# Byte-wide node numbers, tables without GpSimd, and an unrolled edge count in a four-layer graph network

**Trace summary.** How to read it: one execution, slowest core, us unless ns; L and a number is a source line. 1 busy time by engine, 2 the same in 40 slices (tenths; PEclk the granted TensorE clock), 3 DMA queues, 4 the chain that set the end, 5 groups by cost and what they waited for, 6 DMA issues and landing times. The chain is left out here.

```text
span 3673.6 us, 54623 instructions
## 1 busy us (share of the span) xinstructions
PE 2662.6 (72%) x12797; PEld 1590.1 (43%) x12798; DVE 2399.8 (65%) x10977; ACT 1019.0 (28%) x2293; POOL 946.8 (26%) x958
## 2 busy tenths in 40 slices
PE   3666398256888888529974588888862798498988
PEld 1444286123444444316662344444441566244544
DVE  4545565577888888854477788888887445523323
ACT  0656495032000000105532200000010454233333
POOL 0000000045666666300003566666640000000000
PEclk8888798677999999759996799999995999798989
DMA  0000320024889889325532389989850654400000
GB/s 22 0 0 0 125 113 5 11 81 158 282 278 285 281 283 285 123 50 151 150 77 69 116 275 286 284 277 286 279 183 0 167 150 111 191 32 3 12 22 18
DMA packets 396199, 507.05 MB, mean 138 GB/s; under 512 B 29059, under 2 KB 331908, under 8 KB 394532
## 3 DMA queue, kind: packets, MB, share of 16 engines
q0 software_dynamic: 66560, 274.39, 22.5%
q1 hardware_dynamic: 329380, 229.61, 21.7%
HBM read 409.28 MB, written 94.61 MB: 137 GB/s over the span
## 5 line engine op out<-in xcount | busy, mean ns | idle before, releaser
L897 POOL DMA_INDIRECT rows<-row_table,idx x832 | 793.0, 953 | 487.5 <-DVE rows L985 281.2
L942 PE MATMUL z_ps<-xr,hot_ta 128*128 x2496 | 701.9, 391 | 224.7 <-DVE rows L985 154.2
L953 PE MATMUL z_ps<-rows,ident 128*128 128x256 f32 x1664 | 579.8, 431 | 5.3 <-issue 3.8
L1986 PE MATMUL dense_ps<-cnt,h 128*128 128x512 f32 (+1 forms) x1050 | 417.3, 555 | 87.4 <-ACT cnt L1944 83.7
L942 PEld LDWEIGHTS z_ps<-xr,hot_ta 128*128 128x128 bf16 x2496 | 246.6, 99 | 520.8 <-issue 390.5
L985 DVE SCALAR_TENSOR_TENSOR rows<-rows,att_all 128x128 f32<-128x128 f32 x1664 | 422.5, 290 | 27.2 <-remote 16.4
L1011 DVE TENSOR_TENSOR rows<-z_ps,rows 128x256 f32<-128x256 f32 x832 | 348.3, 419 | 116.4 <-PE z_ps L953 80.4
L985 DVE SCALAR_TENSOR_TENSOR rows<-z_ps,att_all 128x128 f32<-128x128 f32 x1664 | 410.7, 282 | 11.8 <-issue 11.4
L1280 PE MATMUL acc_m<-xr,hot_m 128*128 x1984 | 341.1, 294 | 72.8 <-DMA xr<-kept_rows 32.6
L1280 PEld LDWEIGHTS acc_m<-xr,hot_m 128*128 128x128 f32 x1984 | 269.1, 192 | 188.2 <-issue 185.3
L1944 DVE CAST cnt<-counts 128x512 f32<-128x512 uint16 (+1 forms) x261 | 103.0, 397 | 331.5 <-PE dense_ps L1986 308.4
(11 more groups left out here) (397 smaller groups left out, 3782.3 us busy)
## 6 DMA issues: line engine op xcount, KB each, us to landing
xr<-kept_rows SPq DMA_DIRECT2D x124, 512.0 KB
kept_rows<-rows SPq DMA_DIRECT2D x416, 128.0 KB
spread_a<-rel_rows SPq DMA_DIRECT2D x208, 128.0 KB
counts_line<-counts SPq DMA_DIRECT2D x1, 19550.0 KB
counts<-counts_line SPq DMA_DIRECT2D x6, 3200.0 KB
rows<-row_table,idx POOLq DMA_INDIRECT x832
row_table<-xl_ring SPq DMA_DIRECT2D x50, 258.0 KB
rows<-row_table SPq DMA_DIRECT2D x32, 320.0 KB
```

The costliest lines, as they stand in the source:

```text
L897: nc.gpsimd.indirect_dma_start(out=rows[:, u, :], out_offset=None, in_=table, in_offset=bass.IndirectOffsetOnAxis(ap=c.idx[:, n:n + 1], ax ...
L942: nc.tensor.matmul(ps[:, n % Z, :], hot, tile[:, m, 0:HC], start=m == 0, stop=False, skip_group_check=True)
L953: nc.tensor.matmul(ps[:, n % Z, HALF_C:HC], c.ident[:, :], rows[:, n % ROWS, HALF_C:HC], start=False, stop=True, skip_group_check=True).th ...
L1986: last = nc.tensor.matmul(ps[:, SUM, q % 2, 0:size * W_NODES], h[:, k, :], cnt[:, n % BUFS, 0:size * W_NODES], start=k == 0, stop=k == NOD ...
```

**Starting point.**

| stretch | us from the span's start | PE busy | DVE busy | ACT busy | POOL busy | granted PE clock | DMA share |
|---|---|---|---|---|---|---|---|
| edge count | 74 to 392 | 213.86 | 159.69 | 183.75 | 2.32 | 0.86 | 0.00 |
| tables, round 1 | 755 to 876 | 78.83 | 108.48 | 45.59 | 65.36 | 0.77 | 0.21 |
| scores, round 1 | 876 to 1512 | 535.94 | 549.53 | 42.04 | 395.24 | 0.96 | 0.89 |
| tables, round 2 | 1940 to 2085 | 78.83 | 125.44 | 49.28 | 64.00 | 0.72 | 0.20 |
| scores, round 2 | 2095 to 2736 | 537.95 | 557.33 | 42.01 | 389.72 | 0.97 | 0.87 |

**Computes.**

```python
xl = (x @ Wl + bl).reshape(n, H, C)
xr = (x @ Wr + br).reshape(n, H, C)
s = jax.nn.leaky_relu(xl[src] + xr[dst], NEG_SLOPE)
e = jnp.einsum('ehc,hc->eh', s, att)
m = jax.ops.segment_max(e, dst, num_segments=n)
ex = jnp.exp(e - m[dst])
denom = jax.ops.segment_sum(ex, dst, num_segments=n)
alpha = ex / denom[dst]
out = jax.ops.segment_sum(alpha[:, :, None] * xl[src], dst, num_segments=n)
return out.mean(axis=1) + b
```

**Patch.** The relative node numbers go to memory as bytes (255 for a place with no node) and are spread as bytes, so each spread DMA moves half as much; the one-hot comparison reads bytes and still writes bf16. `gat_tables` does nothing on GpSimd: the bias comes in through a matmul with its three bf16 parts, the first part of xr is taken from PSUM and subtracted there by a matmul with a negative identity, and the sum that is scored is one VectorE addition. `gat_scores` reads node tile numbers into TensorE's registers four at a time, two slots early, where it read 32 at once. `count_edges` is written out without the loop, with its register reads in small pieces some slots ahead.

```diff
-        rel_row = sb("rel_row", [SB, SLOT_BLOCKS, P], BF16)
+        rel_row = sb("rel_row", [SB, SLOT_BLOCKS, P], U8)
...
+                link(nc.vector.scalar_tensor_tensor(out=rel[:, :], in0=rel[:, :], scalar=-NO_NODE, in1=valid[:, :],
+                                                    op0=ALU.add, op1=ALU.mult))
                 dve.wait_ge(s["pe"], 3)
-                nc.vector.tensor_copy(rel_row[:, :, :], ps[0:SB, REL:REL + BANK].rearrange("r (b e) -> r b e", e=P))\
+                nc.vector.tensor_scalar(rel_row[:, :, :], ps[0:SB, REL:REL + BANK].rearrange("r (b e) -> r b e", e=P),
+                                        NO_NODE, None, ALU.add)\
...
+                def without_first(t):
+                    pe.wait_ge(s["z"], t + 1)
+                    pe.wait_ge(s["first"], t + 1)
+                    nc.tensor.matmul(ps[:, RIGHT, t % 2, :], minus[:, :], g.xr3[:, t, 0, 0:HC], start=False, stop=True,
+                                     skip_group_check=True).then_inc(s["rest"], 1)
...
-                        pe.wait_ge(s["xr"], t - 1)
+                        pe.wait_ge(s["third"], t - 1)
+                        pe.wait_ge(s["lin"], t - 1)
                     nc.tensor.matmul(ps[:, LEFT, t % 2, :], h_t[:, t % 2, :], g.w[0][:, 0:HC], start=True, stop=True)
-                    nc.tensor.matmul(ps[:, RIGHT, t % 2, :], h_t[:, t % 2, :], g.w[1][:, 0:HC], start=True, stop=True)
+                    nc.tensor.matmul(ps[:, RIGHT, t % 2, :], h_t[:, t % 2, :], g.w[1][:, 0:HC], start=True, stop=False,
+                                     skip_group_check=True)
+                    if t == 0:
+                        pe.wait_ge(s["const"], 1)
+                    nc.tensor.matmul(ps[:, RIGHT, t % 2, :], three[:, :], bias_parts[:, :], start=False, stop=False,
+                                     skip_group_check=True)
                     for k in range(2):
                         last = nc.tensor.matmul(ps[:, LINEAR, t % 2, k * H:(k + 1) * H], h_t[:, t % 2, :],
                                                 g.w[k][:, HC:XLW], start=True, stop=True)
                     last.then_inc(s["proj"], 1)
+                    if t > 0:
+                        without_first(t - 1)
+                without_first(NODE_TILES - 1)
...
                 def second_part(t):
-                    act.wait_ge(s["left"], t + 1)
-                    nc.scalar.copy(g.xr3[:, t, 1, :], left[:, t % RING, :]).then_inc(s["second"], 1)
...
+                    act.wait_ge(s["rest"], t + 1)
+                    nc.scalar.copy(g.xr3[:, t, 1, 0:HC], ps[:, RIGHT, t % 2, :]).then_inc(s["second"], 1)
...
-                    act.wait_ge(s["xr"], t + 1)
-                    nc.scalar.copy(g.xr3[:, t, 0, :], xr[:, t % RING, :]).then_inc(s["first"], 1)
-                    if t >= LAG:
-                        second_part(t - LAG)
...
-            @block.gpsimd
-            def _(pool):
-                for t in range(NODE_TILES):
-                    pool.wait_ge(s["xl"], t + 1)
-                    pool.wait_ge(s["xr"], t + 1)
-                    pool.wait_ge(s["z_used"], t + 1)
-                    nc.gpsimd.tensor_tensor(out=c.rows[:, t % U, 0:HC], in0=xl[:, t % RING, 0:HC],
-                                            in1=xr[:, t % RING, 0:HC], op=ALU.add).then_inc(s["z"], 1)
...
-                    nc.gpsimd.tensor_tensor(out=left[:, t % RING, :], in0=xr[:, t % RING, :], in1=g.xr3[:, t, 0, :],
-                                            op=ALU.subtract).then_inc(s["left"], 1)
+                    if t > 0:
+                        second_part(t - 1)
+                    act.wait_ge(s["z"], t + 1)
+                    nc.scalar.copy(g.xr3[:, t, 0, 0:HC], ps[:, RIGHT, t % 2, :]).then_inc(s["first"], 1)
...
-                    nc.vector.tensor_tensor(out=g.xr3[:, t, 2, :], in0=left[:, t % RING, :], in1=g.xr3[:, t, 1, :],
-                                            op=ALU.subtract).then_inc(s["third"], 1)
...
+                    nc.vector.tensor_tensor(out=g.xr3[:, t, 2, 0:HC], in0=ps[:, RIGHT, t % 2, :],
+                                            in1=g.xr3[:, t, 1, 0:HC], op=ALU.subtract).then_inc(s["third"], 1)
...
-                    nc.vector.tensor_tensor(out=xr[:, t % RING, 0:HC], in0=ps[:, RIGHT, t % 2, :],
-                                            in1=g.b_sum[:, 0:HC], op=ALU.add).then_inc(s["xr"], 1)
-                    if t >= LAG:
-                        scores_of(t - LAG)
-                        third_part(t - LAG)
...
+                    nc.vector.tensor_copy(xl[:, t % RING, HC:XLW], ps[:, LINEAR, t % 2, 0:H])
+                    nc.vector.tensor_copy(linear[:, t, :], ps[:, LINEAR, t % 2, 0:SIDES]).then_inc(s["lin"], 1)
+                    dve.wait_ge(s["xl"], t + 1)
+                    if t > 0:
+                        dve.wait_ge(s["scored"], t)
+                    nc.vector.tensor_tensor(out=z[:, :], in0=ps[:, RIGHT, t % 2, :], in1=xl[:, t % RING, 0:HC],
+                                            op=ALU.add).then_inc(s["z"], 1)
+                    if t > 0:
+                        third_part(t - 1)
+                    dve.wait_ge(s["z"], t + 1)
+                    relu_scores(nc, g, z, part[:, t, :]).then_inc(s["scored"], 1)
+                third_part(NODE_TILES - 1)
...
-    LOAD = 32
+    LOAD = HALF
...
-        spread = ctx.enter_context(nc.sbuf_tensor(fresh(nc, "spread_a"), [P, HOTS, HALF * P], BF16))
+        spread = ctx.enter_context(nc.sbuf_tensor(fresh(nc, "spread_a"), [P, HOTS, HALF * P], U8))
...
             def _(pe):
+                def tiles_at(n):
+                    return nc.values_load_multi_w_load_instructions(
+                        c.slot_tile[0:1, n:n + LOAD], engines=[mybir.EngineType.PE], min_val=0,
+                        max_val=NODE_TILES - 1,
+                        skip_runtime_bounds_check_because="slots hold node tiles by construction")[1]
+                tiles_next = tiles_at(0)
                 for n in range(SLOTS):
                     u, k = n % GROUP, n // HALF
                     if n % LOAD == 0:
-                        tiles = nc.values_load_multi_w_load_instructions(
-                            c.slot_tile[0:1, n:n + LOAD], engines=[mybir.EngineType.PE], min_val=0,
-                            max_val=NODE_TILES - 1,
-                            skip_runtime_bounds_check_because="slots hold node tiles by construction")[1]
+                        tiles = tiles_next
+                    if n % LOAD == LOAD // 2 and n + LOAD < SLOTS:
+                        tiles_next = tiles_at(n // LOAD * LOAD + LOAD)
                     if n % HALF == 0:
                         pe.wait_ge(s["hot_t"], k + 1)
                     if n >= Z:
...
-                with dve.Fori(0, WSLOTS // G) as i:
-                    for k in range(2):
-                        at = bass.ds(i * G + k * PART, PART)
-                        dve.wait_ge(s["added"], G // 2 * i + (k + 1) * QUADS)
...
+                for n in range(WSLOTS // PART):
+                    k, at = n % BUFS, slice(n * PART, (n + 1) * PART)
+                    if n >= BUFS:
+                        dve.wait_ge(s["added"], (n - BUFS + 1) * QUADS)
...
             def _(pe):
+                def sums_at(n):
+                    return load(t.now, 0, n * PART, PART, mybir.EngineType.PE, BANKS * BANK - W_COLS)
+                def clears_at(n):
+                    return load(t.bank, 1, n * QUADS, QUADS, mybir.EngineType.PE, (BANKS - 1) * BANK)
...
-                with pe.Fori(0, WSLOTS // G) as i:
-                    now = load(t.now, 0, i * G, G, mybir.EngineType.PE, BANKS * BANK - W_COLS)
-                    following = load(t.bank, 1, i * (G // 2), G // 2, mybir.EngineType.PE, (BANKS - 1) * BANK)
-                    for u in range(G):
-                        k, r = u // PART, u % PART
...
-                        if u % 2:
-                            last.then_inc(s["added"], 1)
-                            pe.wait_ge(s["taken"], G // 2 * i + u // 2 + 1)
-                            nc.tensor.matmul(ps[:, bass.ds(following[u // 2], 2 * W_COLS)], c.zeros[:, 0:P],
-                                             c.zeros[:, 0:2 * W_COLS], start=True, stop=True, skip_group_check=True)
+                sums_next, clears_next = sums_at(0), clears_at(0)
+                for m in range(WSLOTS):
+                    n, r = m // PART, m % PART
+                    if r == 0:
+                        sums_now, clears = sums_next, clears_next
+                        pe.wait_ge(s["hot"], 2 * n + 2)
+                    if r == 2 and n + 1 < WSLOTS // PART:
+                        sums_next = sums_at(n + 1)
+                    if r == 5 and n + 1 < WSLOTS // PART:
+                        clears_next = clears_at(n + 1)
+                    last = nc.tensor.matmul(ps[:, bass.ds(sums_now[r], W_COLS)], hot_lo[:, n % BUFS, r // 2, :, r % 2],
```

(137 more changed lines are left out.)

29 lines of the change are left out of this document (2 added, 27 removed).

**Forecast.** The prediction took three stages between barriers to pass their gains straight to the end: 80 us from the edge count, 40 from the scores, none from the tables. It forecast 3555 us, range 3475 to 3635.

**Outcome.** The edit hardly moved the run time (+0.32%).

The changed kernel takes 3684.82 us in the median of 13 runs (3681.99 to 3690.27), the kernel before 3673.92 us in 13 runs beside it: 1.0032 of the time, with a 95% interval of 1.0023 to 1.004. It is slower by 0.3%, where a gain of 3% was forecast. The profiled execution took 3689.81 us; its span is 3687.8 us.

The account below looks back on a forecast made before the run.

Parts of the forecast that it names:

- the same pace as now, about 4.4 us for each of 25 tiles: Tables: despite the new order chaining projections, copy of xl, second and third parts, each tile keeps its pace; no gain.
- With them the slow scores of 751 ns: Tables: removing the GpSimd additions also removes slow scoring operations of 751 ns each, against 290 in the scores stage.
- The edge count, a gain of 80 us to about 225: Edge count: written out with reads ahead, it falls from about 305 us towards the ScalarE copies' 184, to about 225.
- The scores, a gain of 40 us: Scores: shorter register reads and half the spread traffic remove some stops; net 20 us a round, 40 in all.
- the 90 that were allowed for: Scores: the byte comparison may run perhaps 90 ns slower than its 357 ns, 19 us for 208 of them.
- The strongest case for slower: Byte comparison takes twice as long, VectorE loses 75 us in scores, edge count gains nothing: 3750 us; slower given 0.06.

**Why the prediction was wrong.**

**The main cause.** The new tables' stage takes 155.8 and 156.9 us in the two rounds instead of 119.6 and 119.5, 73.6 us in all, and that eats the 64 us which the edge count gained. With the old tables put back and the rest of the change kept, the kernel took 3609.83 us instead of 3684.82. The stage is slow because the third part of a tile's xr is now computed from the PSUM bank itself, so TensorE cannot project the tile two ahead before VectorE is done: projections, copy of xl, sum, third part and the next projections form one loop. With four banks for that projection instead of two, and all the work kept, the stage took 87.7 us and the kernel 3546.68 us.

**The step that failed: "the same pace as now, about 4.4 us for each of 25 tiles".** The prediction named a chain of waits in the new tables (projections, copy of xl, second part, third part) and then gave it the old pace without adding it up, so that the stage stood in the sum at "no gain" and cost 73.6 us. With durations from the kernel before, the chain as it was named already comes to 5.0 us a tile: four projection matmuls at the 780 ns that the prediction quotes, and 586, 621 and 690 ns for the copy, the second part and the third part (750 to 885 us):

```profile
L797 DVE TENSOR_TENSOR xr<-left_over,xr 128x520 bf16<-128x520 f32 x25 | 17.2, 690 | 0.0
...
L753 ACT CAST xr<-left_over 128x520 bf16<-128x520 f32 x25 | 15.4, 621 | 1.0 <-POOL left_over L786 1.0
...
L765 ACT COPY xl_ring<-tab_ps 128x512 f32<-128x512 f32 x25 | 14.6, 586 | 5.1 <-PE tab_ps L738 5.1
```

The loop also holds the matmuls of the bias and of the linear terms, which the prediction did not name, and in place of the second part, which runs beside it, the sum that is scored. Measured, it takes 4.71 us a tile at the full clock (2.4 GHz) and up to 6.41 us where most of its matmuls run at the lower one (1.2 GHz): the projections and the small matmuls behind them take 2.5 or 4.2 us, and the copies and additions between take 2.2 us either way. From the first tile's projections to the last tile's the mean is 5.84 us (140.2 us for 24 steps). Even at the full clock the loop is slower than the pace that was forecast.

**Why the clock did not show before.** The granted clock of the stage was 0.77 before and is 0.77 after; it did not get worse. Before, the pace came from VectorE (busy 107.6 of 119.6 us) with GpSimd's additions beside it: from the sixth tile on it was 4.36 us whether a pair of projection matmuls took 1.12 us or 2.07, so slow matmuls were hidden. The change put TensorE into the loop, and there each slow tile is paid for. With six more matmuls per tile put into TensorE's gap, their results unread, and nothing else altered, the clock was 0.92, a tile took 4.56 us, the stage 128.7 us and the kernel 3625.18 us. That gives back 27.1 of the 36.2 us lost in a round, nearly all of it by the clock; the 9 us left are a loop that is longer than the old order even so, and its slow first tiles. The Trainium skill, page "TensorE: Matmul & The Clock Gate", section "A second HAM failure mode: psum-queue depth-cycling", reports of a bf16 kernel that short idles of TensorE between groups of matmuls that cycle through PSUM banks let the clock swing between its two levels. This case's traces, with f32 projections, agree: clock 0.77 with the gaps, 0.92 with them filled, 0.91 with them removed.

**"With them the slow scores of 751 ns": right, and without effect.** The prediction had the slow scores go with GpSimd's additions. They did: VectorE's scoring operation takes 286 ns without the additions beside it, and VectorE's busy time in the stage fell from 107.6 to 67.0 us. But VectorE's busy time was no longer what the stage waited for.

**The edge count, a gain of 80 us to about 225: right in kind, too large.** From the first matmul on the slots to the last it took 242.5 us instead of 305.0, and what follows starts 64.1 us earlier. The stops per round of 16 slots went, and the granted clock rose from 0.87 to 0.99 (a matmul takes 258 ns instead of 288). What was mis-sized are the register reads that remain: TensorE still stops for 59.9 us in 188 short pieces, which fall where the program has its 194 groups of reads, and ScalarE still waits 93.1 us for TensorE. No run took these reads out, so their price is not shown by itself.

**The scores, a gain of 40 us: wrong, there was none.** The two rounds took 651.2 and 647.9 us instead of 645.8 and 648.7, and in three more kernels with the same scores 644.7 to 648.0. The prediction took the stops between VectorE and TensorE for the price of long register reads and of spread traffic. With the spread DMA at its old size and the rest changed the kernel took 3683.59 us against 3684.82. With the numbers as bf16 again it took 3682.74, and its scores, which differ from those of before by the short register reads, took 648.2 and 646.4 us. So neither was on the path. The byte comparison became slower by 133 ns (477 instead of 344), more than the 90 that were allowed for, and that cost next to nothing either: with every comparison done twice, which is 208 more of them at 477 ns, the kernel took 3694.29 us, 9.5 us more. So VectorE, busy 571 of 651 us in the first round's scores, does not set the pace alone. What does stays open; of what was tried (comparison time, spread bytes, register reads) it is none. The gathers' stream was not tried, although the DMA engines are busy for a share of 0.84 of that stage.

**The strongest case for slower** was a byte comparison of twice the time together with an edge count that gains nothing, 3750 us. The kernel did become slower, but by the stage that had been put at zero.

**What to carry to other kernels.**

When a change takes an intermediate buffer away and works from the PSUM bank instead, draw the loop that the bank closes, and count how many tiles may be in it: with two banks TensorE stood in the loop and the stage took 156 us, with four it took 88 us with the same 275 matmuls. Add the loop up from durations on record before giving it the old pace, and cost the part that TensorE holds at both clock levels; a stage whose pace does not follow the clock hides slow matmuls, and a change that puts TensorE into its loop lays them bare. And a wait between two engines is not yet a price: test what removing its supposed cause is worth before it goes into a sum.

**What the runs showed of the hardware.**

- Extra matmuls paid for themselves: 6 per tile with results that nobody reads raised the granted clock of the tables from 0.77 to 0.92 and took 59.6 us off the kernel (3684.82 to 3625.18 us, in both rounds together).
- The comparison of 512 elements into bf16 took a median of 344 ns from bf16 and 477 ns from bytes, 133 ns more. The Trainium skill, page "VectorE: DVE Perf Modes", section "What auto-detection actually checks", lets an operation with one source, in SBUF, take the mode of four elements a cycle only where all its tensors have 16 bits, and else the mode of two. An estimate from that page's 0.96 GHz is 512/2 - 512/4 = 128 cycles, 133 ns more, and the rows agree.
- VectorE's scoring operation took 751 ns on average (273 to 1354) in a stage where GpSimd added tiles beside it, and 286 ns (281 to 291) in the same stage without GpSimd.
